# Adaptive-layer-norm transformer block: the attention output weight loaded before the attention-norm stage instead of after it

## The edit

`Wo_sb` and `borow` get a scope of their own, opened after the attention's SBUF is closed and before the norm stage's `ao_t`, and closed after the output projection. Their two loads are issued at the start of the norm stage, behind a fence of the attention stage (its engines, its q/k loads and its `ao` stores), in place of the fence behind the norm stage. The first `p_ob` matmul now waits for the fence of the norm stage and for the Wo load; the other fifteen wait for nothing of their own.

```diff
--- before.py
+++ after.py
@@ -870,6 +870,14 @@
     n_ao_stores = [("sas0", p.n("sas0")), ("sas1", p.n("sas1"))]
 
     asc.close()
+    wsc = ExitStack()
+    Wo_sb = SB(wsc, "Wo_sb", [128, KT * H], BF16)
+    borow = SB(wsc, "borow", [1, H], F32)
+    aofence = fence(dma=("sqk0", "sqk1", "sas0", "sas1"))
+    nbo = p.dma("sync", borow[0:1, :], bo_d[None, :], waits=aofence, inc="sb1")
+    won = p.dma("gpsimd", Wo_sb[:, :].rearrange("p (k n) -> p k n", k=KT),
+                Wo_d[:, :].rearrange("(k p) n -> p k n", p=128), waits=aofence, inc="swo")
+
     aosc = ExitStack()
     ao_t = SB(aosc, "ao_t", [128, 8 * H], BF16)
     p_tr2 = [PS(aosc, "ptr2a", [128, 1024], BF16), PS(aosc, "ptr2b", [128, 1024], BF16)]
@@ -955,13 +963,11 @@
     aosc.close()
 
     osc = ExitStack()
-    Wo_sb = SB(osc, "Wo_sb", [128, KT * H], BF16)
     gac_r = SB(osc, "gac_r", [128, H], F32)
     ga_eff_r = SB(osc, "ga_eff_r", [128, H], F32)
     gabo_r = SB(osc, "gabo_r", [128, H], F32)
     boe_r = SB(osc, "boe_r", [128, H], F32)
     boerow = SB(osc, "boerow", [1, H], F32)
-    borow = SB(osc, "borow", [1, H], F32)
     x1_sb = SB(osc, "x1_sb", [128, 2 * H], F32)
     evac32 = SB(osc, "evac32", [128, 1024], F32)
     p_y = [PS(osc, "py%d" % i, [128, 512]) for i in range(4)]
@@ -970,16 +976,13 @@
 
     ofence = fence(dma=("sqk0", "sqk1", "sas0", "sas1", "sal0", "sal1",
                         "sal2", "sal3", "sal4", "sal5", "sal6", "sal7"))
-    nbo = p.dma("sync", borow[0:1, :], bo_d[None, :], waits=ofence, inc="sb1")
-    won = p.dma("gpsimd", Wo_sb[:, :].rearrange("p (k n) -> p k n", k=KT),
-                Wo_d[:, :].rearrange("(k p) n -> p k n", p=128), waits=ofence, inc="swo")
     for kt in range(KT):
         for ch in range(2):
             p.emit("tensor", lambda e, kt=kt, ch=ch: e.matmul(
                 p_ob[0:1, ch * 512:(ch + 1) * 512], lnbT_b[:, kt:kt + 1],
                 Wo_sb[:, kt * H + ch * 512: kt * H + (ch + 1) * 512],
                 start=(kt == 0), stop=(kt == KT - 1), skip_group_check=True),
-                waits=[won, ("act", 1)],
+                waits=ofence + [won] if (kt == 0 and ch == 0) else None,
                 inc="pe" if (kt == KT - 1 and ch == 1) else None)
     pn = p.n("pe")
     p.emit("vector", lambda e: e.scalar_tensor_tensor(
@@ -1111,6 +1114,7 @@
     tap("gabo", gabo_r[:, :], [("dve", d_gabo)])
     tap("gaeff", ga_eff_r[:, :], [("dve", d_gabo)])
     osc.close()
+    wsc.close()
     tsc.close()
     pre.close()
```

## The program it belongs to

```python
# x: (8, 4096, 1024) f32, HEADS = 8, HD = 128, FFN width 4096
mod = (silu(c) @ wmod).reshape(8, 6, 1, -1)
sa, ca, ga, sb, cb, gb = mod parts          # ga, gb: magnitude at least 0.25
h = layernorm(x) * (1 + ca) + sa
q, k, v = h @ Wq + bq, h @ Wk + bk, h @ Wv + bv        # 8 heads
attn = softmax(q @ k^T / sqrt(128))
out1, out2 = attn @ v1, attn @ v2           # v heads 0..3 and 4..7, each twice
a = out1 - lam * out2                       # lam from lambda_q1, k1, q2, k2
a = 0.2 * (layernorm(a) * ln_w + ln_b)      # "attention norm"
x = x + ga * (a @ Wo + bo)                  # "output projection"
h = layernorm(x) * (1 + cb) + sb
x = x + gb * (gelu(h @ w1 + b1) @ w2 + b2)
```

## The kernel as it stood

| | |
|---|---|
| median of 3 runs | 3260.76 us |
| profiled execution, its own time | 3257.86 us |
| its span (slowest core, 3) | 3256.3 us |
| spans of the 8 cores | 3230.2 to 3256.3 us |
| PE busy | 2697.2 us (83%) |
| ACT busy | 1655.2 us (51%) |
| DVE busy | 784.6 us (24%) |
| norm stage, from the first ao_t load to the last tT copy | 1916.0 to 2000.1 us |
| first matmul of the output projection | 2043.9 us |
| granted TensorE clock, mean of core 3 | 0.925 |

### Its profile

The page is one execution under the profiler, slowest core; times in us unless marked ns, Lnnn a source line. Parts: engine busy times, 40 slices in busy tenths (PEclk is TensorE's granted clock), DMA queues, the critical chain, the costliest instruction groups (busy, mean ns, idle before and its releaser), DMA issues.

```text
span 3256.3 us, 50247 instructions; the slowest of 8 cores (3230.2 to 3256.3 us)
## 1 busy us (share of the span) xinstructions
PE 2697.2 (83%) x19760; PEld 1581.9 (49%) x19760; DVE 784.6 (24%) x1606; ACT 1655.2 (51%) x2273; POOL 271.4 (8%) x288
## 2 busy tenths in 40 slices
PE   3457778786999999999999963773699999999998
PEld 0223333333656565655656642331466566665665
DVE  0132222235230403223040044680111110111101
ACT  0024333004989898998989985451223233232331
POOL 1001101120000000000000000550010000100001
PEclk9968878897999999999999975995899999999999
DMA  5632111220010110101010023569401010010100
GB/s 92 112 69 71 65 65 37 71 94 27 10 34 8 36 34 8 34 11 34 8 34 11 8 68 94 174 208 158 82 33 46 33 46 27 34 45 33 46 27 27
DMA packets 93165, 175.28 MB, mean 54 GB/s; under 512 B 49923, under 2 KB 49923, under 8 KB 89862
## 3 DMA queue, kind: packets, MB, share of 16 engines
q0 software_dynamic: 25920, 88.09, 11.2%
q1 hardware_dynamic: 67014, 83.95, 8.8%
HBM read 151.05 MB, written 58.72 MB: 64 GB/s over the span
## 4 chain that ended last, share of the span: by engine, by line
PE 54%; ACT 22%; DMA 7%; DVE 7%; issue 6%; SPq 3%; DVEq 0%; POOLq 0%; ACTq 0%; POOL 0%
ACT expT L793 19%; PE pu L1271 14%; PE py L1299 14%; PE pdn L581 7%; PE qk L784 5%; SPq L49 3%; PE pv L547 2%; PE pv L551 2%; DMA x_scr<-x_sb 2%; DMA wmod_sb<-wmod 2%; PE avA L811 2%; PE avB L811 2%; PE p_pr L726 1%; PE avC L811 1%; ACT deadout L891 1%
## 5 line engine op out<-in xcount | busy, mean ns | idle before, releaser
L793 ACT ACTIVATE expT<-qk,Bneg 128x1024 bf16<-128x1024 f32 x1024 | 1046.4, 1144 | 83.7 <-PE qk L784 76.8
L784 PE MATMUL qk<-qT,kT 128*128 128x512 bf16 x2048 | 609.1, 381 | 32.3 <-ACT expT L793 30.9
L1282 ACT ACTIVATE g_sb<-pu,b1pT 128x256 bf16<-128x256 f32 x512 | 242.2, 473 | 613.3 <-PE pu L1271 612.3
L1271 PE MATMUL pu<-h2T,w_sb 128*128 128x256 bf16 x4096 | 453.2, 273 | 2.8 <-ACT h2T L1254 1.3
L1299 PE MATMUL py<-w_sb,g_sb 128*128 128x512 bf16 x2048 | 444.6, 380 | 0.0
L1271 PEld LDWEIGHTS pu<-h2T,w_sb 128*128 128x128 bf16 x4096 | 367.4, 97 | 89.4 <-issue 5.3
L811 PEld LDWEIGHTS avA<-v_aug,expT 128*128 128x128 bf16 x3072 | 252.9, 97 | 251.0 <-issue 21.5
L811 PE MATMUL avA<-v_aug,expT 128*128 128x129 bf16 x3072 | 343.1, 221 | 9.7 <-ACT expT L793 9.7
L811 PE MATMUL avB<-v_aug,expT 128*128 128x129 bf16 x3072 | 345.0, 222 | 1.6 <-DVE ao_ch L851 1.6
L1299 PEld LDWEIGHTS py<-w_sb,g_sb 128*128 128x128 bf16 x2048 | 199.8, 98 | 237.9
L811 PE MATMUL avC<-v_aug,expT 128*128 128x129 bf16 x2048 | 285.9, 222 | 1.5 <-DVE ao_ch L851 1.5
(11 more groups left out here) (192 smaller groups left out, 1894.5 us busy)
## 6 DMA issues: line engine op xcount, KB each, us to landing
x_tiles<-x SPq DMA_DIRECT2D x64, 512.0 KB, 3.9
x_scr<-x_sb POOLq DMA_DIRECT2D x32, 512.0 KB, 4.9
w_sb<-w POOLq DMA_DIRECT2D x8, 2048.0 KB, 58.4
x1f<-x_scr SPq DMA_DIRECT2D x16, 1024.0 KB, 6.0
out<-x2st SPq DMA_DIRECT2D x32, 512.0 KB, 2.9
wmod_sb<-wmod POOLq DMA_DIRECT2D x24, 512.0 KB, 5.4
qT_scr<-qstg POOLq DMA_DIRECT2D x64, 128.0 KB, 2.1
kT_scr<-qstg POOLq DMA_DIRECT2D x64, 128.0 KB, 2.1
```

What stands on the lines that cost most here:

```text
L784: p.emit("tensor", lambda e, pp=pp, kt=kt, qc=qc, half=half, qT=qT, kTs=kTs: e.matmul(qk_ps[pp][:, half * 512:(half + 1) * 512], kTs[:, kt ...
L793: p.emit("scalar", lambda e, pp=pp, ppe=ppe, h=h: e.activation(expT[:, ppe * QCW:(ppe + 1) * QCW], qk_ps[pp][:, :], AF.Exp, scale=ISQ, bia ...
L1271: p.emit("tensor", lambda e, ppu=ppu, mt=mt, kt=kt, ppb=ppb: e.matmul(p_u[ppu][:, :], w1_sb[:, kt * FF + mt * 128: kt * FF + (mt + 1) * 12 ...
L1282: p.emit("scalar", lambda e, ppu=ppu, mt=mt: e.activation(g2_sb[:, mt * SBW:(mt + 1) * SBW], p_u[ppu][:, :], AF.Gelu, bias=b1pT[:, mt:mt + ...
```

## On the chip

New time over old: 0.9964, so close to no change.

The changed kernel takes 3247.47 us (median of 10 runs) against 3260.75 us for the kernel before: a ratio of 0.9964 with a 95% interval of 0.9953 to 0.9976, so faster by 11.7 us (7.8 to 15.3). Ratios and intervals are taken from the executions in the fast state alone, medians from all of them. The forecast was 3242 us, 3236 to 3250.

What follows compares the result with a forecast made beforehand. The prediction took TensorE's wait for the Wo load, between norm stage and p_ob, to lie on the path that sets the end. Removing 22.4 us, less 2 for first tiles and 2 for clock, takes 3260.8 to 3242 us, range 3236 to 3250.

Steps and rivals of the forecast that it cites:

- The wait was on the path: Seam of norm stage and p_ob: all engines idle until Wo lands; loading early removes 22.4 us.
- Only the first tiles are exposed: Start of norm stage: Wo load shares DMA engines with ao_t loads; later tiles hide it, cost 2 us.
- The rival with the weight load ahead of the tiles: Norm stage: Wo packets go first, start some 18 us late, 3263 us; chances given only as same 0.04, slower 0.02.
- The clock: p_ob and first broadcasts: TensorE's faster clock after the idle may go, costing about 2 us, 0.9 for each.
- The sum: Whole kernel: 22.4 - 2 - 2 = 18.4 us gained, so 3260.8 becomes about 3242 us.

## Looking back

### Why the prediction was right, and what was mis-sized

**The wait was on the path and went away: right.** The forecast read that all compute engines stood still while the output weight (Wo) was loaded between the attention-norm stage and the output projection, which begins with the p_ob matmuls (ln_b times Wo). With the load issued at the start of the norm stage, the gap between the last copy of that stage and the first p_ob matmul shrank from 19.5 to 1.5 us (median of the 8 cores). This is the main cause of the outcome: 18.0 us of exposed load time removed, of which 13.3 us between the medians of the times (3260.75 to 3247.47), or 11.7 us by the ratio, arrive at the end.

**Its size was taken from the worst core.** The forecast had 22.4 us, nearly the whole gap of 22.5 us on core 3, the slowest of the profiled execution. Of such a gap 1.5 us stay in the changed kernel, on every core, so 21.0 us could go there. And core 3 had the longest load: 21.0 us to land, where the eight cores took 17.3 to 21.0 us, 18.0 in the median. In other executions another core is the slowest (core 7 and core 4 in the two traces of the change), so the median core is the better base.

**The step that failed: "Only the first tiles are exposed", 2 us.** The norm stage grew by 4.8 us in one trace of the change and by 4.0 in another. The forecast set the steady need of the stage (0.38 of the DMA engines) beside the issue of each load of a tile (`ao_t`) several tiles ahead, and concluded that all but the first tiles were safe, at 2 us. But at the start of the stage no tile is ahead: eight loads are issued within 5 us, and with 4 MB of weights in flight beside them their longest landing rose from 4.8 to 5.7 us (by core) to 15.7 to 18.5 us (14.9 to 18.1 in the second trace). The first tile came only about 1 us late; on core 7 VectorE then waited another 1.66, 0.99 and 0.69 us for the third, the fourth and the sixth tile, and the sixth landed 13.93 us after its issue. Three comparisons bear this out. With the same load put behind the third tile, at a DMA share of 1.10 (1.09 in the change), the stage took 89.7 us against 89.4 before, and p_ob started 3.6 to 4.6 us earlier than in the two traces of the change. With an idle copy of the load added to the kernel before, the stage grew by 3.1 us; the 0.9 to 1.7 us that this falls short of the change are explained only for 0.3 us. And the changed kernel taken again lost 4.0 us.

**The rival with the weight load ahead of the tiles: fell.** The forecast's strongest way to no gain was that the weights' packets go first on the shared DMA engines. It needed the norm stage to start some 18 us late. The first tile was used 3.87 us after its issue (2.89 us before). The Trainium skill, page "DMA: Bandwidth & Descriptors", section "Queues, rings and completion order", says that each DMA engine takes turns between the queues that have work, packet by packet. The trace agrees in kind: tiles and weights progressed together, at 258 GB/s and a share of 1.09 on core 7, and the Wo load was held up as well: 22.5 us to land in the median of the cores, against 18.0 before.

**The clock: no loss.** The forecast gave back 2 us because TensorE's short burst at the faster clock, seen after its long idle, might go away with it. It stayed. The windows of the change on core 7 (stretch, length, busy time of PE, PEld, DVE, ACT and POOL, granted clock, DMA share, GB/s):

```profile
2010.00:2013.00 3.00, 3.00 (x10) 0.97 (x9) 0.00 (x0) 0.00 (x0) 0.00 (x0) 0.66 0.00 0
2013.00:2019.00 6.00, 3.85 (x9) 0.96 (x7) 4.38 (x9) 1.57 (x3) 0.00 (x0) 0.99 0.00 0
2019.00:2028.00 9.00, 6.68 (x8) 1.77 (x9) 0.00 (x0) 1.88 (x4) 0.00 (x0) 0.50 0.00 1
```

The same stretch before, core 3:

```profile
2025.00:2028.00 3.00, 3.00 (x10) 1.00 (x9) 0.00 (x0) 0.00 (x0) 0.00 (x0) 0.62 0.00 0
2028.00:2031.00 3.00, 2.16 (x6) 0.59 (x5) 2.31 (x4) 0.60 (x1) 0.00 (x0) 0.95 0.00 0
2031.00:2044.00 13.00, 9.37 (x11) 2.12 (x10) 2.06 (x6) 2.39 (x4) 0.00 (x0) 0.50 0.00 1
```

In both the clock rises from 0.50 (1.2 GHz) to nearly 1.0 (2.4 GHz) during the dense p_ob matmuls and falls again in the broadcasts, where TensorE waits for ACT between the pairs, whether 23.62 or 2.62 us of idle lay before. From p_ob to the first projection matmul each core takes 18.9 to 21.7 us, in the change as before it (19.4 to 21.3); the medians are 19.5 us in one trace of the change and 21.3 us in the other and before.

**The sum.** Forecast: 22.4 - 2 - 2 = 18.4 us. Measured, on the median core, at the first projection matmul (the wait that went, the longer norm stage, and the difference between p_ob and that matmul): 18.0 - 4.8 + 0.8 = 14.0 us in one trace, 18.0 - 4.0 - 0.3 = 13.7 us in the other. Behind it the projection stage took the same time (149.7 us before; 149.7 and 149.2 after). The stretch from there to the first feed-forward matmul, in which the feed-forward's weights and bias are loaded, varied by several us from core to core and trace to trace in every kernel, so the gain at the end of the span reads 10.5 us in one trace and 14.1 us in the other. The time on record, 3247.47 us, is 5.5 us above the forecast and within its range; of the 18.4 us forecast 13.3 came. The direction and the mechanism were right; the net of 18.4 us was too high by 2.0 to 2.8 us of contention and by 4.4 us of wait (22.4 against 18.0: 1.4 us that stay at the seam and 3.0 us by which core 3's load was longer than the median core's), against which 2 us of clock loss did not come. That the errors partly cancelled was luck.

### What to carry to other kernels

A bulk load moved ahead into a running stage is paid for where that stage's own buffers are still empty. Once they are filled, the same transfer at the same DMA share can cost next to nothing: started behind the third tile it cost this stage 0.3 us instead of 4.0 to 4.8. Size an exposed load by the median of all cores, not by the slowest core of one execution, and hold a change's gain against the spread of the later stages that it does not touch.

### What the runs showed of the hardware

- A load of 2 MB of bf16 cast from 4 MB of float32, beside four loads of 512 KB (`x_tiles`), landed in 17.3 to 21.0 us by core in the kernel before and in 18.9 to 21.5 us in the same place of the kernel with the idle copy; beside the start of the norm stage in 18.8 to 24.3 us (the two traces of the change and the idle copy); beside its steady state in 17.9 to 20.4 us.
- Eight loads of 256 KB issued in one burst beside the weight load landed up to 18.5 us after their issue, while the median over the stage's 32 loads was 2.6 to 3.0 us by core (2.6 to 2.8 before): the median of a group of DMAs hides such a head.
- The stretch from the last projection matmul to the first feed-forward matmul, which the change does not touch, takes 118.5 to 127.5 us by core over the five traces. It is the largest scatter between the seam and the end. In the kernel before, the chain of waits passes there, on every core, through the last of 32 bias loads of 0.5 KB (`b1T`) and stays on it for 21.2 to 24.7 us, beside eight weight loads of 2 MB each. No run tried to move these loads.
